# A two-layer attention, convolution and expert kernel: row statistics stored with the rows, interleaved band strips, and the tap scale moved into the signs

## The chip, the cores and the metric

The kernel runs on one core of one Trainium2 chip. The metric is the device time of one execution in microseconds. Every number below is from one chip; the profile is one execution taken by the hardware profiler.

## The reference

The input x has 16 images of 128 channels and 128 x 128 pixels. Four operators follow one another, each added to x after a layer norm over the 128 channels of a pixel:

1. a linear attention: queries and keys are projected, normalised and turned into exponentials of 128 random features; `out = ctx * qp * d_inv * 0.1` ("queries" and "keys" below);
2. a mixture of experts: of each image, 64 experts pick the 8 pixels with the highest gate score, two matrix products with a GELU between them, and the result is scattered back;
3. a depthwise 3 x 3 convolution, which is where most of the change lies:

```
xq, wq = sign(x), sign(weight)
out = dwconv(xq, weight, channels) + dwconv(x, wq, channels)
```

4. a second mixture of experts like the first.

## The kernel before

**Stages.** They follow each other in time: `band_tables` (a table of tap values and a zero fill in DRAM), `keys`, `queries` (writes the rows x1, one row of 128 channels per pixel), `experts` layer 0 (gathers 64 x 128 rows by indirect DMA, adds the result, scatters the rows back), `convolve` (reads x1, writes x3), `experts` layer 1, `to_channels`.

**The convolution as matrix products.** An image lies in SBUF as `X[x, parity, y, c]`, the pixel column x on the partitions. A vertical neighbour is a shift along y in the free dimension; a horizontal neighbour is a shift across partitions, and is done by TensorE with a 128 x 128 band matrix as the stationary operand that holds three taps on its three diagonals. For each channel there are 9 such matrices (`kind` 0: signs of the taps in bf16, 1 and 2: high and low half of the taps in f16; times three `dy`), and 12 matmuls of 127 or 128 columns: two parts of the normalised input against kind 0, the signs of the input against kinds 1 and 2. Two channels make a unit, two units a chunk of four channels, 32 chunks an image.

**Where the band matrices come from.** `band_tables` fills 39 MB of DRAM with zeros (32 DMAs on ACT's queue, L1524) and ACT waits for them at L1525; during `keys` SP writes the taps of channel c into its matrices with one strided DMA per step (`write_band`, L1539 to L1544, called in L226). In `convolve` SP loads one unit at a time (L1654): 128 partitions by two channels by 9 matrices of 132 columns, into a ring of four buffers `band`. The weights of a matmul are 128 adjacent elements of it (L1685).

**The order of work in `convolve`.** Every engine runs its own loop over the chunks u, and semaphores join them (`until`). For chunk u, POOL normalises (L1936 subtracts the mean, L1938 multiplies by rstd; X is read with a stride of a whole row of channels), ACT makes the high part and the signs (L1735, L1736), DVE the low part (L1874), PE does the 48 matmuls (L1686), and DVE adds the result to X, one instruction per channel, since each channel has its own scale `unscale` (L1820). POOL runs three chunks ahead, ACT and DVE two. Between these the previous image is drained in 16 pairs of 8 rows: row statistics (L1829), rstd by a power on POOL (L1952), scaling (L1750 on ACT, L1945 on POOL), turning (L1696), gate score (L1704), copies (L1742, L1759), the best eight (L1881, L1887), store to x3 (L1773) and then load of the next image's rows into the place freed (L1781). For the next image DVE takes row statistics of every row it loads (L1850), works out mean and variance (L1857 to L1867), and POOL takes the power -0.5 (L1956), four times per image.

**Queries.** PE, ACT and DVE form a row tile; one step later DVE takes its statistics (L610), and POOL turns them into rstd in seven small instructions (L629 to L640) for the gate score, and divides (L649). SP stores the 128 channels of each row (L814).

**Experts layer 0.** Its last block is a loop over images on DVE; `finish` adds the experts' outputs to the gathered rows `G` (L1395), and POOL scatters them (L1347).

## Time and profile before

| | us |
|---|---|
| three runs | 9522.05, 9526.78, 9535.74; median 9526.78 |
| the profiled execution, its time | 9537.82 |
| the profiled execution, its span | 9536.2 |

The page gives for the whole span: PE busy 80%, DVE 78%, POOL 68%, ACT 54%. A share over the whole span is an average over stages of different kinds, so it is to be read by stage; the granted TensorE clock (PEclk, tenths of full speed) and the DMA share stand beside it:

```profile
## 2 busy tenths in 40 slices
PE   4999999989899999989457587877877888367676
PEld 3888888888888888888446466666666666256444
DVE  4999999989898898989714689989989989615322
ACT  2666666678888888888400155445445445300122
POOL 2777777767777777777421698888888889322443
PEclk9999999999999999999756799999999999756666
DMA  5222222223333333333133699899898898232899
```

A slice is 238 us. The first nine are keys, the next ten queries, then two and a half of experts, the thirteen in which DMA stands at 8 or 9 are the convolution.

### The profile page before, as it was taken

How to read it: one execution, taken by the hardware profiler on the slowest of the kernel's cores; microseconds unless marked ns; L12 is line 12 of the kernel's file. 1: busy time of each engine (PE TensorE's matmuls, PEld its weight loads, DVE VectorE, ACT ScalarE, POOL GpSimd, SP SyncE). 2: the span in 40 equal slices, each digit the busy share in tenths (PEclk: the TensorE clock that was granted, in tenths of full speed). 3: DMA queues.
4: the chain of work that ended last, by engine and by line, in shares of the span. 5: the costliest groups of instructions: out<-in, count | busy, mean ns of one | idle time of the engine just before them, and what ended most of it. 6: DMA issues, size and time to landing. Idle time of an engine off the chain costs nothing. (4 is left out here: it accounts for less than half of the span.)

```text
span 9536.2 us, 227064 instructions
## 1 busy us (share of the span) xinstructions
PE 7608.3 (80%) x63295; PEld 6796.0 (71%) x63295; DVE 7432.4 (78%) x22922; ACT 5111.4 (54%) x14354; POOL 6520.8 (68%) x8672
## 2 busy tenths in 40 slices
PE   4999999989899999989457587877877888367676
PEld 3888888888888888888446466666666666256444
DVE  4999999989898898989714689989989989615322
ACT  2666666678888888888400155445445445300122
POOL 2777777767777777777421698888888889322443
PEclk9999999999999999999756799999999999756666
DMA  5222222223333333333133699899898898232899
GB/s 214 75 75 71 75 75 71 75 77 105 100 105 99 103 103 104 102 103 105 44 85 90 236 325 310 306 322 313 305 319 313 306 321 306 96 91 83 346 400 384
DMA packets 1039338, 1701.80 MB, mean 178 GB/s; under 512 B 224241, under 2 KB 554609, under 8 KB 1001329
## 3 DMA queue, kind: packets, MB, share of 16 engines
q1 hardware_dynamic: 906864, 1232.71, 39.5%
q10 hardware_dynamic: 82432, 308.59, 8.8%
q0 software_dynamic: 49152, 151.04, 4.1%
q8 instruction: 266, 4.36, 0.2%
q14 instruction: 624, 5.10, 0.2%
HBM read 1238.83 MB, written 452.04 MB: 177 GB/s over the span
## 5 line engine op out<-in xcount | busy, mean ns | idle before, releaser
L1686 PE MATMUL ps_conv<-cv_parts,cv_band 128*128 128x127 f16 (+1 forms) x12288 | 1519.8, 228 | 311.5 <-DMA cv_band<-bands 191.4
L1686 PE MATMUL ps_conv<-cv_signs,cv_band 128*128 128x127 f16 (+1 forms) x12288 | 1516.0, 227 | 5.5 <-issue 5.5
L1686 PEld LDWEIGHTS ps_conv<-cv_parts,cv_band 128*128 128x128 bf16 x12288 | 1002.1, 102 | 513.1 <-issue 221.7
L1686 PEld LDWEIGHTS ps_conv<-cv_signs,cv_band 128*128 128x128 f16 x12288 | 998.8, 102 | 6.1 <-issue 6.1
L845 PE MATMUL ps_queries<-ctx,qa_qt 128*128 (+1 forms) x4096 | 834.5, 349 | 191.9 <-ACT qa_qt L900 113.1
L1820 DVE SCALAR_TENSOR_TENSOR cv_x<-ps_conv,unscale,cv_x 128x128 f32<-128x128 f32 x2048 | 836.1, 478 | 174.0 <-PE ps_conv L1686 153.9
L1735 ACT ACTIVATE cv_parts<-cv_norm 128x512 f16<-128x512 f32 x512 | 322.8, 631 | 1181.8 <-POOL cv_norm L1938 1174.7
L845 PEld LDWEIGHTS ps_queries<-ctx,qa_qt 128*128 128x128 f32 x4096 | 683.4, 196 | 296.6 <-issue 137.5
L1936 POOL TENSOR_TENSOR cv_norm<-cv_x,cv_mean 128x512 f32<-128x512 f32 x512 | 790.5, 1544 | 98.2 <-DVE cv_parts L1874 80.6
L886 ACT ACTIVATE qa_qp<-qa_qb,qa_bias,qa_sc 128x128 f32<-128x128 f32 x2048 | 841.9, 491 | 9.2 <-POOL qa_bias L980 9.2
L248 PE MATMUL ps_keys<-wk,ka_x 128*128 128x192 f32 x4096 | 841.8, 328 | 0.0
L309 ACT ACTIVATE ka_kp<-ka_kb,ka_bias,ka_sc 128x128 f32<-128x128 f32 x2048 | 841.5, 485 | 0.0
L951 DVE SCALAR_TENSOR_TENSOR qa_qb<-ps_queries,qa_rs,bq 128x192 f32<-128x192 f32 x2048 | 710.1, 409 | 85.9 <-PE ps_queries L835 78.7
L835 PE MATMUL ps_queries<-wq,qa_x 128*128 128x192 f32 x4096 | 757.8, 328 | 7.8 <-DMA qa_x<-in_x 5.3
L344 DVE SCALAR_TENSOR_TENSOR ka_kb<-ps_keys,ka_rs,bk 128x192 f32<-128x192 f32 x2048 | 744.7, 409 | 7.8 <-PE ps_keys L248 3.2
L1938 POOL TENSOR_TENSOR cv_norm<-cv_norm,cv_rs 128x512 f32<-128x512 f32 x512 | 719.2, 1405 | 40.2
L259 PE MATMUL ps_keys<-ka_kp,ka_xt 128*128 128x129 f32 x4096 | 645.6, 281 | 104.5 <-ACT ka_kp L309 104.4
L936 DVE SCALAR_TENSOR_TENSOR qa_x<-ps_queries,qa_dinv,qa_x 128x192 f32<-128x192 f32 x2048 | 704.2, 406 | 0.1
L259 PEld LDWEIGHTS ps_keys<-ka_kp,ka_xt 128*128 128x128 f32 x4096 | 576.3, 192 | 140.5 <-issue 77.6
L835 PEld LDWEIGHTS ps_queries<-wq,qa_x 128*128 128x128 f32 x4096 | 660.3, 192 | 11.2 <-DMA qa_x<-in_x 5.6
L895 ACT COPY qa_x<-ps_queries 128x384 f32<-128x384 f32 x1024 | 439.2, 480 | 399.8 <-PE ps_queries L860 250.7
L248 PEld LDWEIGHTS ps_keys<-wk,ka_x 128*128 128x128 f32 x4096 | 643.9, 191 | 0.2
(286 smaller groups left out, 21246.5 us busy)
## 6 DMA issues: line engine op xcount, KB each, us to landing
cv_band<-bands SPq DMA_DIRECT2D x1024, 594.0 KB, 6.0
ka_x<-in_x SPq DMA_DIRECT2D x128, 1024.0 KB, 4.8
qa_x<-in_x SPq DMA_DIRECT2D x128, 1024.0 KB, 5.1
x_rows<-qa_x SPq DMA_DIRECT2D x512, 256.0 KB, 2.3
cv_x<-x_rows ACTq DMA_DIRECT2D x256, 512.0 KB, 6.3
x_rows<-cv_x ACTq DMA_DIRECT2D x256, 512.0 KB, 6.8
tc_x<-x_rows SPq DMA_DIRECT2D x512, 256.0 KB, 9.0
out<-tc_o POOLq DMA_DIRECT2D x512, 256.0 KB, 6.2
```

Source lines behind the costliest of these rows:

```text
L248: last = nc.tensor.matmul(ps[:, u % 4, 192 * e:192 * e + 192], x[:, s, 128 * t:128 * t + 128], k.wk[:, :], start=True, stop=True)
L259: last = nc.tensor.matmul(ps[:, 6 + s % 2, 0:129], xt[:, s, t, 0:128], kp[:, s % 2, t, :], start=t == 0, stop=t == T - 1)
L309: last = nc.scalar.activation(kp[:, s % 2, t, 0:128], kb[:, s, t, 64:192], ACT.Exp, bias=bias[:, s, t:t + 1], scale=sc[:, s, t:t + 1])
L344: last = v.scalar_tensor_tensor(kb[:, s, t, :], ps[:, u % 4, 192 * e:192 * e + 192], rs[:, s, t:t + 1], k.bk[:, :], ALU.mult, ALU.add)
L835: last = nc.tensor.matmul(ps[:, e, 192 * a:192 * a + 192], x[:, c, 128 * tt:128 * tt + 128], k.wq[:, :], start=True, stop=True)
L845: last = nc.tensor.matmul(ps[:, 4 + e, 193 * a:193 * a + 193], qt[:, s2 % 2, 128 * t:128 * t + 128], k.ctx[:, bass.ds(i2 // 2, 1), :].rear ...
L886: last = nc.scalar.activation(qp[:, s2 % 2, t, :], qb[:, s2 % 8, t, 64:192], ACT.Exp, bias=bias[:, h, tt:tt + 1], scale=sc[:, h, tt:tt + 1])
L951: last = nc.vector.scalar_tensor_tensor(qb[:, s % 8, t, :], ps[:, e, 192 * a:192 * a + 192], rs[:, tt:tt + 1], k.bq[:, :], ALU.mult, ALU.add)
L1686: last = nc.tensor.matmul(out[:, to], weights.bitcast(BF16) if kind == 0 else weights, moving, start=dy == 1 and step == 0, stop=dy == 2 a ...
L1820: last = v.scalar_tensor_tensor(X[:, q, :, c], ps[:, u % 4, 128 * n:128 * n + 128], k.unscale[:, c:c + 1], X[:, q, :, c], ALU.mult, ALU.add)
L1936: gp.tensor_tensor(norm[:, u % 2, :, :], x, by_row[0], ALU.subtract).then_inc(made.sem, 1)
L1938: gp.tensor_tensor(norm[:, u % 2, :, :], norm[:, u % 2, :, :], by_row[1], ALU.mult).then_inc(made.sem, 1)
```

## The change

- **Row statistics with the rows.** Rows of x1 become 130 wide (`R1`): element 0 is twice the mean, element 1 the variance plus 1e-5, then the channels. `queries` writes them on POOL with one more small instruction per tile, and SP stores a tile one step later, when they are there. `experts` layer 0 recomputes them for the rows that it changes. `convolve` no longer takes statistics on load; DVE forms rstd from the stored variance by a bit trick and three Newton rounds, twice per image; POOL's power L1956 goes.
- **Interleaved band strips.** A unit's 18 matrices lie interleaved: `band[x, unit, column, matrix]`. In DRAM there is one block of 32 x 34 columns per unit, 2.6 MB for all, made in `band_tables` with one DMA. The four buffers are zeroed once; a unit is then four DMAs, one per block of 32 rows on the diagonal. The weights of a matmul are 128 elements that lie 18 elements apart.
- **The scale carried by the signs.** ACT writes the signs to `plain` and then, in four more instructions of one channel each, multiplies them by the channel's scale; the tap signs are no longer scaled, so one constant 2^-12 serves all channels and DVE adds four channels in one instruction.

The diff, cut to what the prediction speaks of:

```
@@ keys, SP
-                        write_band(sp, k, i * LAP + s)
@@ row_deviation (POOL, queries)
+    gp.tensor_tensor(rows[:, :, 0], bn[:, :, 1], bn[:, :, 4], ALU.add)
     gp.tensor_tensor(w[:, 0, :], bn[:, :, 1], bn[:, :, 4], ALU.subtract).then_inc(g.dev.sem, 1)
...
-    gp.tensor_tensor(w[:, 1, :], w[:, 0, :], w[:, 3, :], ALU.add).then_inc(g.dev.sem, 1)
+    gp.tensor_tensor(rows[:, :, 1], w[:, 0, :], w[:, 3, :], ALU.add).then_inc(g.dev.sem, 1)
@@ queries, SP
-                    if live(RO):
+                    if live(RO + ST):
...
+                        until(sp, g.rn.dev, i, 8 * (s - RO - ST) + 6)
+                        settle(sp)
@@ experts, finish(b), layer 0
+                            for q in range(4):
+                                last = v.bn_stats(bn[:, 4 * b + q, :], G[:, 4 * b + q, wide_row])
+                            last.then_inc(rowed, 1)
+                            dve.wait_ge(rowed, 4 * b + 2)
+                            v.tensor_tensor(G[:, 4 * b:4 * b + 4, 0], s4[:, :, 1], s4[:, :, 4], ALU.add)
+                            v.tensor_tensor(w4[:, 0, :], s4[:, :, 1], s4[:, :, 4], ALU.subtract)
+                            v.scalar_tensor_tensor(w4[:, 1, :], s4[:, :, 2], 1e-5 * C, s4[:, :, 5], ALU.add, ALU.add).then_inc(rowed, 1)
+                            dve.wait_ge(rowed, 4 * b + 3)
+                            v.scalar_tensor_tensor(w4[:, 2, :], w4[:, 0, :], 0.25, w4[:, 0, :], ALU.mult, ALU.mult).then_inc(rowed, 1)
+                            dve.wait_ge(rowed, 4 * b + 4)
+                            v.scalar_tensor_tensor(G[:, 4 * b:4 * b + 4, 1], w4[:, 1, :], 1.0 / C, w4[:, 2, :], ALU.mult, ALU.add) \
+                                .then_inc(added, 1)
@@ constants
-BAND = W + 4
-RECORD = 152576
-FILLS = 32
+MATS = 2 * TAPS
+BLOCK = 32
+STRIP = (BLOCK + 2) * MATS
+RECORD = 20480
+FILLS = 8
@@ band_tables, ACT
-                act.wait_ge(k.zeroed, 16 * FILLS)
@@ band_tables, SP
+                for h in range(2):
+                    sp.dma_start(unit_rows.rearrange("u (d h m) -> u d h m", d=3, h=2)[:, :, h, :],
+                                 tap_rows.rearrange("(u h) (d m) -> u h d m", h=2, d=3)[:, h, :, :],
+                                 allow_slow_non_contiguous=True).then_inc(spread, 16)
+                sp.wait_ge(spread, 48)
+                sp.wait_ge(zeroed, 16 * FILLS)
+                shifted = k.bands[:, 0:BLOCK * (STRIP + MATS)].rearrange("u (r e) -> r u e", r=BLOCK)
+                sp.dma_start(shifted[:, :, 0:3 * MATS], unit_rows.rearrange("(a u) e -> a u e", a=1)
+                             .broadcast_to([BLOCK, UNITS, 3 * MATS]), allow_slow_non_contiguous=True).then_inc(k.banded, 16)
@@ convolve, set-up
+                nc.vector.memset(band[:, :, :, :], 0.0)
@@ convolve, SP
-                    sp.dma_start(band[:, unit % 4, :, :], k.bands[2 * unit:2 * unit + 2, 0:128 * TAPS * BAND]
-                                 .rearrange("c (x r) -> x c r", r=TAPS * BAND)).then_inc(band_in[unit % 4], 16)
+                    for block in range(128 // BLOCK):
+                        rows, first = slice(BLOCK * block, BLOCK * block + BLOCK), BLOCK * block
+                        sp.dma_start(band[rows, unit % 4, first:first + BLOCK + 2, :].rearrange("r q m -> r (q m)"),
+                                     k.bands[unit, 0:BLOCK * STRIP].rearrange("(r e) -> r e", r=BLOCK)).then_inc(band_in[unit % 4], 16)
@@ convolve, PE
-                                    weights = band[:, unit % 4, n, BAND * m + 2:BAND * m + 2 + W]
+                                    weights = band[:, unit % 4, 1:1 + W, TAPS * n + 3 * kind + dy]
@@ convolve, ACT
-                        nc.scalar.activation(signs[:, u % 4, :, :], norm[:, u % 2, :, :], ACT.Sign).then_inc(high.sem, 1)
+                        until(act, signed, b, u)
+                        nc.scalar.activation(plain[:, :, :], norm[:, u % 2, :, :], ACT.Sign).then_inc(high.sem, 1)
+                        until(act, high, b, u + 1)
+                        for n in range(4):
+                            c = 4 * u + n
+                            last = nc.scalar.activation(signs[:, u % 4, n, :], plain[:, n, :], ACT.Copy, scale=k.tap_scale[:, c:c + 1])
+                        last.then_inc(signed.sem, 1)
@@ convolve, DVE
-                        for n in range(4):
-                            c = 4 * u + n
-                            last = v.scalar_tensor_tensor(X[:, q, :, c], ps[:, u % 4, 128 * n:128 * n + 128], k.unscale[:, c:c + 1],
-                                                          X[:, q, :, c], ALU.mult, ALU.add)
-                        last.then_inc(added.sem, 1)
+                        x = X[:, q, :, 2 + 4 * u:2 + 4 * u + 4].rearrange("p y c -> p c y")
+                        v.scalar_tensor_tensor(x, ps[:, u % 4, :].rearrange("p (c y) -> p c y", c=4), 2.0 ** -12, x, ALU.mult, ALU.add) \
+                            .then_inc(added.sem, 1)
-                    def statistics2(pair):
-                    def deviation2(batch):
...
+                        for pair in range(8 * half, 8 * half + 8):
+                            dve.wait_ge(x_in[pair], (i + 2) * 16)
+                        m, y = mean[:, q, rows], rs2[:, q, rows]
+                        v.tensor_scalar(m, X[:, q, rows, 0], 0.5, None, ALU.mult)
+                        done(v.tensor_scalar(v2[:, :], X[:, q, rows, 1], 9e-6, None, ALU.subtract))
+                        done(v.tensor_scalar(bits[:, :], v2[:, :].bitcast(U32), 1, None, ALU.logical_shift_right))
+                        done(v.tensor_copy(guess[:, :], bits[:, :]))
+                        done(v.tensor_scalar(y.bitcast(U32), guess[:, :], -1.0, float(0x5F3759DF), ALU.mult, ALU.add))
+                        for _ in range(ROUNDS):
+                            done(v.scalar_tensor_tensor(w2[:, 0, :], v2[:, :], -0.5, y, ALU.mult, ALU.mult))
+                            done(v.tensor_tensor(w2[:, 1, :], w2[:, 0, :], y, ALU.mult))
+                            done(v.scalar_tensor_tensor(y, w2[:, 1, :], 1.5, y, ALU.add, ALU.mult))
@@ convolve, POOL
-                    def root2(batch):
...
```

`X` is `[128, 2, 128, 130]` after the change, so the stride with which L1936 and L1820 walk over it goes from 512 to 520 bytes, and a store to x3 leaves out two elements in each row of it.

## Rows read from the trace of the kernel before

**Rows 1.** Windows: length, busy of PE PEld DVE ACT POOL, clock, DMA share, GB/s

```profile
2000.00:4680.00 2680.00, 2434.12 (x17413) 2309.24 (x17412) 2381.70 (x7074) 2224.63 (x8032) 2018.92 (x5120) 0.96 0.32 101
5300.00:8250.00 2950.00, 2299.15 (x27648) 1932.15 (x27648) 2574.28 (x7848) 1433.10 (x2968) 2540.34 (x1472) 0.93 0.87 304
...
7680.00:7860.00 180.00, 145.52 (x1769) 123.29 (x1768) 164.12 (x504) 91.31 (x190) 161.06 (x95) 0.94 0.91 319
```

**Rows 2.** One instruction per image of ACT's queue: duration min/median/max, first and last start

```profile
L1769 ACTq FUSED_REGOPS  x14: 37/37/37, 5659.6 to 7987.2; - x14
```

**Rows 3.** Waits in 5600 to 7900: us in total, times, longest

```profile
ACT cv_parts L1735 <- POOL cv_norm L1938: 761.6, 267, 11.3
PE ps_conv L1686 <- DMA cv_band<-bands: 140.5, 152, 4.1
```

**Rows 4.** Timeline of the start: start us, duration us

```profile
29.33 0.33 SPq L1532 DMA_DIRECT2D tap_rows<-bd_table  x1
123.97 1.78 DVE L208 MEMSET acc<- 128x2064 f32 x1 [94.48 <-PEq L1464]
```

**Rows 5.** Groups by form in 5600 to 7900: busy us, mean ns | idle before

```profile
L1936 POOL TENSOR_TENSOR cv_norm<-cv_x,cv_mean 128x512 f32<-128x512 f32 x412 | 637.1, 1546 | 74.4 <-DVE cv_parts L1874 56.8 <-ACT cv_signs L1736 12.1 <-issue 5.5
L1956 POOL TENSOR_TENSOR cv_rs<-cv_v,cv_power 128x32 f32<-128x32 f32 x51 | 276.8, 5428 | 87.8 <-DVE cv_v L1867 87.8
L1945 POOL TENSOR_TENSOR cv_xr<-cv_x,cv_rs 128x512 f32<-128x512 f32 x205 | 235.1, 1147 | 0.0
```

**Rows 6.** Timeline, DVE and ACT instructions in convolve and experts

```profile
6499.82 1.63 DVE L1850 BATCH_NORM_STATS2 cv_bn<-cv_x 128x6 f32<-128x128 f32 x8
6501.37 1.66 DVE L1820 SCALAR_TENSOR_TENSOR cv_x<-ps_conv,unscale,cv_x 128x128 f32<-128x128 f32 x4
6501.93 1.27 ACT L1750 ACTIVATE cv_xr<-cv_x,cv_rs 128x128 f32<-128x128 f32 x4
...
5203.21 0.69 DVE L1395 TENSOR_TENSOR e_G<-e_ps,e_G 128x512 f32<-128x512 f32 x1
5211.38 0.69 DVE L1395 TENSOR_TENSOR e_G<-e_ps,e_G 128x512 f32<-128x512 f32 x1
```

**Rows 7.** Timeline: last step of a deviation, first normalisation

```profile
5316.91 0.19 DVE L1867 SCALAR_TENSOR_TENSOR cv_v<-cv_w 128x32 f32<-128x32 f32 x1
5344.26 1.51 POOL L1936 TENSOR_TENSOR cv_norm<-cv_x,cv_mean 128x512 f32<-128x512 f32 x1
```

**Rows 8.** Timeline of PE: matmul groups of two, turning, scoring

```profile
6502.49 1.04 PE L1696 MATMUL ps_conv<-ident,cv_xr 128*128 128x128 f32 x8
6503.37 0.28 PE L1686 MATMUL ps_conv<-cv_parts,cv_band 128*128 128x128 f16 x2
6505.95 0.28 PE L1686 MATMUL ps_conv<-cv_signs,cv_band 128*128 128x127 f16 x2
6508.28 1.94 PE L1704 MATMUL ps_conv<-cv_xt,cv_wgate 128*128 128x512 f32 x4
6515.09 0.42 PE L1686 MATMUL ps_conv<-cv_parts,cv_band 128*128 128x128 f16 x2
6516.37 0.42 PE L1686 MATMUL ps_conv<-cv_parts,cv_band 128*128 128x128 f16 x2
```

**Rows 9.** Weight loads: duration ns min/median/max; rows*columns of the array, form

```profile
L1686 PEld LDWEIGHTS ps_conv<-cv_signs,cv_band x12288: 95/98/152, 5349.3 to 8154.6; 128*128 128x128 f16 x199
L1246 PEld LDWEIGHTS e_ps<-e_W,e_hg x1024: 102/151/151, 4904.4 to 8695.4; 128*16 128x16 f32 x171
L1370 PEld LDWEIGHTS e_ps<-e_part,e_same x1024: 186/192/338, 5154.3 to 8841.0; 128*128 128x128 f32 x171
```

**Rows 10.** Band loads on SP's queue: duration ns, and the first four, us

```profile
L1654 SPq DMA_DIRECT2D cv_band<-bands x1024: 367/368/1914, 5302.3 to 8146.5; - x171
5302.32 2.14 SPq L1654 DMA_DIRECT2D cv_band<-bands  x4
```

**Rows 11.** Timeline: a small POOL instruction in queries

```profile
3000.08 0.20 POOL L629 TENSOR_TENSOR g_var<-g_bn 128x4 f32<-128x4 f32 x1
```

More of the change, by code:

```diff
@@ L20 @@
 E, HID = 64, 512
+R1 = C + 2
 K_AMP = 6.0 ** 0.5
@@ L609, in tile_statistics @@
 def tile_statistics(nc, g, s, t, rows):
-    last = nc.vector.bn_stats(g.bn[:, s % 4, t, :], rows[:, t, 0:C])
+    last = nc.vector.bn_stats(g.bn[:, s % 4, t, :], rows[:, t, 2:R1])
     if t == 3:
@@ L618, in row_statistics, with row_deviation @@
         tile_statistics(nc, g, s, t, rows)
-def row_deviation(nc, pool, g, k, i, s):
+def row_deviation(nc, pool, g, k, i, s, rows):
     gp = nc.gpsimd
@@ L1014, in experts @@
     NG = 4 * nb
+    width = (R1, C)[layer]
+    wide_row = slice(width - C, width)
     with ExitStack() as scope:
@@ L1523, in _ @@
                 for n in range(FILLS):
-                    act.dma_start(k.bands.rearrange("c (n e) -> c n e", n=FILLS)[:, n, :], zero[:, :]).then_inc(k.zeroed, 16)
-                act.wait_ge(k.zeroed, 16 * FILLS)
+                    act.dma_start(k.bands.rearrange("c (n e) -> c n e", n=FILLS)[:, n, :], zero[:, :]).then_inc(zeroed, 16)
             @block.sync
@@ L1567, in sb @@
             return scope.enter_context(nc.sbuf_tensor(name, shape, dt))
-        X = sb("cv_x", [128, 2, 128, C])
+        X = sb("cv_x", [128, 2, 128, R1])
         norm = sb("cv_norm", [128, 2, 4, 128])
         parts = sb("cv_parts", [128, 4, 2, 4, 128], F16)
-        signs = sb("cv_signs", [128, 4, 4, 128], F16)
-        band = sb("cv_band", [128, 4, 2, TAPS * BAND], F16)
+        plain = sb("cv_plain", [128, 4, 128], BF16)
+        signs = sb("cv_signs", [128, 4, 4, 128], BF16)
+        band = sb("cv_band", [128, 4, W + 2, MATS], F16)
         xr = sb("cv_xr", [128, 2, 8, C])
@@ L1749, in scale @@
                             at = 8 * (pair % 2) + y
-                            last = nc.scalar.activation(xr[:, pair % 2, y, :], X[:, 1 - par, 8 * pair + y, :], ACT.Copy,
+                            last = nc.scalar.activation(xr[:, pair % 2, y, :], X[:, 1 - par, 8 * pair + y, 2:R1], ACT.Copy,
                                                         scale=rs3[:, (pair // 2) % 2, at:at + 1])
@@ L1810, in _ @@
             def _(dve):
-                for f in (low, added, stats3, dev3, best, stats2, dev2):
+                for f in (low, added, stats3, dev3, best, root2):
                     f.prime(dve)
@@ L1828, in statistics3 @@
                         for y in range(8):
-                            last = v.bn_stats(bn3[:, q, 8 * (pair % 2) + y, :], X[:, 1 - par, 8 * pair + y, :])
+                            last = v.bn_stats(bn3[:, q, 8 * (pair % 2) + y, :], X[:, 1 - par, 8 * pair + y, 2:R1])
                         last.then_inc(stats3.sem, 1)
@@ new lines, in roots2, with done @@
+                    def roots2(half):
+                        rows, q = slice(64 * half, 64 * half + 64), 1 - par
+                        n = ROOT_STEPS * half
+                        def done(made):
+                            nonlocal n
+                            n += 1
+                            made.then_inc(root2.sem, 1)
+                            until(dve, root2, i + 1, n)
+                        for pair in range(8 * half, 8 * half + 8):
[10 more added lines that the diff above has]
+                            done(v.scalar_tensor_tensor(y, w2[:, 1, :], 1.5, y, ALU.add, ALU.mult))
@@ L1922, in _ @@
             def _(pool):
-                for f in (made, pow3, scaled_p, pow2):
+                for f in (made, pow3, scaled_p):
                     f.prime(pool)
@@ L1968, in body @@
                                     root3(pair // 2)
-                        if load_live:
-                            for pair in pairs_at(u, STAT_LAG):
-                                if pair % 4 == 3:
-                                    root2(pair // 4)
                 blocks(pool, body)
```

134 lines of the change are left out of this document (56 added, 78 removed).

## The prediction

> **What bounds the kernel now.** I read the page's slices first: they show where each stage lies and that no stage has one idle-free engine throughout. Then windows by stage. In the convolution, 2950 us of the 9536, DVE is busy 2574, POOL 2540, PE 2299, and the DMA engines 87% of the time; ACT has 1433 [rows 1]. A window of 180 us in its steady part says the same: DVE 164, POOL 161, PE 146, ACT 91, DMA 0.91 [rows 1]. The reader should see that four resources are nearly full and none is alone, so a gain on one of them moves the time only as far as the next one allows. One instruction that runs once per image starts 14 times from 5659.6 to 7987.2 us [rows 2]: 2327.6 / 13 = 179.0 us per image. The busiest engine fills 164 of 180 us, 91%; the rest is lost where in-order queues wait for one another. The waits say which way the chain runs: ACT stands before L1735 for POOL's normalisation, 762 us in all, and PE waits for bands 140 us in 2300 [rows 3], 11 us per image. So POOL and DVE set the pace and the band DMA adds stalls to it.
>
> The start is different: between the last step of the tables at 29.33 us and the first instruction of `keys` at 123.97 nothing computes, DVE stands 94.48 us at the end of the block [rows 4]. ACT is waiting there for the zero fill.
>
> **The change, part by part.**
>
> *Start.* 39 MB of zeros become 2.6 MB, one fifteenth of the 95 us in which they drain: 6 us. In its place the path has three small DMAs, tap rows, then two rearrangements side by side, and the wait for the zeros; the strided write of the strips is issued and not waited for. Two landings follow one another behind 29.33; a small DMA on an idle queue should take some 2 us, and beside the fill up to 8, an estimate, so the block ends between 34 and 46. I take 40: 123.97 - 40 = 84 us saved (78 to 90). This stall is on the path of everything, so it counts in full. `write_band` in `keys` sat on SP's queue, which otherwise waits for PE; I take nothing for it.
>
> *Queries.* POOL gets one more instruction of four columns per tile, 0.20 us at most [rows 11], 512 times: 102 us of POOL, which is busy 2019 of 2680 us where PE is busy 2434 [rows 1]. PE covers it. If the cover fails it costs those 102 us; if the queue on POOL only delays a few handovers it costs some. SP stores one step of 5.2 us (2680 / 512) later and waits for POOL; behind it in SP's queue are the loads of x, issued several steps ahead. I take +4 us (0 to 102).
>
> *Experts layer 0.* `finish` on DVE gets four row statistics at 1.63 / 8 = 0.204 us [rows 6], five small instructions at 0.19 [rows 7], and three waits of about 0.04. That is 0.82 + 0.95 - overlap = about 1.75 us per image. From one L1395 to the next are 8.17 us [rows 6], and DVE's queue is full in them, so 16 x 1.75 = 28 us on the path (20 to 32).
>
> *Stage start of the convolution.* The first normalisation starts at 5344.26, behind four batches of statistics of which the last but three ended at 5316.91 with L1867 [rows 7]. 16 loads, then 26 small steps in place of it: first normalisation about 14 us earlier. Zeroing the band buffers adds about 4. Net -10 (-18 to 0).
>
> *DVE, per image.* Gone: 128 row statistics x 0.204 = 26 us [rows 6], and 24 small instructions. Added: 26 small instructions that each wait for the one before, 26 x 0.22 = 6 us, as much as what goes. The additions: 32 x 1.66 us now [rows 6]. The new one does 512 elements at once. Bounds: 0.69 us for 512 elements with one operand in PSUM and nothing strided [rows 6], and 1.66 if the elements cost all of it. Fixed cost is saved three times, the stride is not; I take 1.2, nearer the upper row since that one has the same strides: 32 x 0.46 = 15 us. DVE: 164 - 26 - 15 = 123 us.
>
> *POOL, per image.* Four powers x 5.43 us go [rows 5]: 161 - 22 = 139 us. Its walk over X has 520 bytes of stride for 512; nothing in the trace tells them apart, I take no change.
>
> *ACT, per image.* The signs keep their instruction; four copies with a scale are added, like L1750, 1.27 us for four [rows 6], plus about 0.1 for the wait on the signs: 32 x 1.37 = 44 us. 91 + 44 = 135, and ACT issues 32 DMAs per image which the page does not count as busy, about 0.37 each: 12. So 147 us, now the fullest. Bounds: below, half of it, if two-byte data count for half (-22); above, 32 x 1.7 = 54 (+10), if the wait on the signs costs 0.4 and not 0.1.
>
> *Band DMA.* 594 KB per unit become four times 39 KB; X's traffic stays. From 0.91 busy about half is left, and the 11 us of band waits per image should go. But SP issues four DMAs per unit instead of one. One takes 0.368 us, and the first four back to back 2.14 us with what stands between them [rows 10]. 64 x 2.14 = 137 us per image: under ACT's 147, and hidden by the ring of four units. The stores to x3 now break into pieces of 512 bytes; three steps lie between a store and the load that waits for it.
>
> *PE, per image.* 48 matmuls span 6503.37 to 6505.95 plus one pair: 56 ns each. 1536 x 0.056 = 86 us; 16 turnings of 1.04 and 16 scorings of 1.94 add 48 [rows 8]. With clock dips about 139 us. All this holds if weights that lie 36 bytes apart load as fast as adjacent ones, which no row shows. What the rows do show: at the lower clock, the longest durations, an f16 load of 128 columns takes 152 ns, an f32 load of 16 columns 151, an f32 load of 128 columns 338 [rows 9]. The f32 column costs (338 - 151) / 112 = 1.67 ns, so 16 of them cost 27 and 124 are fixed; the 128 f16 columns cost 28 ns together, 0.22 each, about four columns in one clock of 0.83 ns. So the weight load has room: 28 ns of reading at 1.2 GHz against a matmul pitch of 107, (6516.37 - 6515.09) / 12 [rows 8]. At the upper clock the pitch is 56. A strided read may cost twice as much and still hide.
>
> The Trainium skill, "TensorE: Matmul & The Clock Gate", section "Weight-path perf modes", says that a load of 128 non-f32 weights is read in four chunks of 32 columns at once, packed or strided; the 28 ns agree with it, and by it nothing changes for PE. "Advanced Engine Details and Errata" of the same skill, section "SBUF Cachelines", says that accesses which each hit another 16-byte line pay a penalty, and no two of these weights share a line; by that rule the load grows, which is the second rival below.
>
> From outside PE, the nearest rows of a stride: POOL takes 1546 ns over X with a stride and 1147 without [rows 5], 0.78 ns per element. If 128 columns pay that one after another, a load grows by 100 ns, to 28 + 100 less what overlaps: pitch 107 to 128 instead of 56. If the four chunks pay it side by side, 25 ns, and it hides. I take the hidden end, because the load's time now says that four columns are read together, but only just.
>
> *Sum.* Fullest engine 147 (ACT), POOL 139, PE 139, SP 137, DVE 123. With today's fill of 91% to 94%: 147 / 0.94 = 156 us per image. 179 - 156 = 23, times 16 images = 368 us. Against the profiled execution's own 9537.8 us: -84 (start) - 368 - 10 + 28 + 4 = -430, so 9108. The three runs' median lies 11 us lower: 9526.8 - 430 = 9097, say 9100 us.
>
> **Rivals.**
>
> *ACT is the new bound and loses time as well.* ACT's copies at 1.7 us per chunk and each chain signs, copies, matmul closed late: (91 + 54 + 12) / 0.91 = 172 us per image, 7 x 16 = 112 gained, with the -62 of the other terms 9527 - 174 = 9350. For it: ACT is where L1735, L1742 and L1759 all queue. Against: ACT runs two chunks ahead, and waits 762 us for POOL now.
>
> *The strided weights slow every matmul (slower).* Place: L1686. Price: the pitch goes from 56 to about 110 ns. PE: 1536 x 0.110 = 169, + 48 + 5 of waits = 222 us per image, 43 x 16 = +688; with the other terms +626, 10150 us. It decides once PE passes ACT, at a pitch of (156 - 53) / 1536 = 67 ns; the kernel is slower than before from (183 - 53) / 1536 = 85 ns. For it: DVE and POOL both pay for strides on the same memory. Against: the 28 ns above. If the array's lower activity also brought the lower clock, the 48 us of f32 work would double: another +700.
>
> *In between:* pitch 75 ns, 115 + 53 = 168 us per image, 9290.
>
> *The strips do not do what they are for.* The waits for bands go, but POOL's queue was the pace and its 22 us are all that is gained, at the same waste as now: 139 + 18 = 157 us per image. That gives the same time as my forecast, 9110, so only the lines tell them apart.
>
> **How the numbers follow.** The forecast (149 to 167 us per image, 8950 to 9280) 0.50; ACT's rival or the middle pitch, 9280 to 9500, 0.17; slow weights, 9900 to 10200 and above, 0.30; faster than 8950, 0.03. A difference of 0.2%, 19 us, is what can be told from none. Faster 0.68, the same 0.02, slower 0.30. The likeliest case's own range is 8950 to 9280; the range that leaves out less than 2 in 10 has to reach over both signs, 8950 to 10200.
>
> **What would show it.** First `keys` instruction near 40 us, not 124. One pair of matmuls in L1686 per 0.11 us as now and LDWEIGHTS of cv_band at 98 ns median: forecast; 0.2 us and over 150 ns: the slow rival. The once-per-image instruction 156 us apart. ACT fuller than POOL in a steady window, DMA share about half, no wait on cv_band among the large ones. L1820's successor 1.2 us. If SP's queue shows no idle time, the four issues are the bound. I am wrong if the period is over 170 with the pitch unchanged, or if the experts and queries stages grow by over 60 us together.

## The result, and the profile after

The changed kernel takes 9368.1 us (median of 4 runs, 9361.6 to 9372.2), the kernel before 9530.6 on the same chip (9522.1 to 9535.7, 4 runs): ratio 0.983, 95% interval 0.9819 to 0.9842. It is 162 us faster; the forecast was 430. The profiled execution has a span of 9366.2 us.

The stages, as marks of the two traces (before minus after, in time from the span's start): the first instruction of `keys` 81.7 us earlier, the first maximum of the experts' first stage, behind `queries`, 91.8 earlier, the start of the convolution's stage 67.5, its first normalisation 73.7, the end of the convolution 169.0, the end of the kernel 170. So what lies around the convolution gained about what the forecast gave it, and the convolution gained about 95 us where 368 were forecast.

The start, timeline of SyncE's queue and VectorE after (start us, duration us); it answers [rows 4]:

```profile
29.22 0.33 SPq L1558 DMA_DIRECT2D tap_rows<-bd_table  x1
34.15 1.82 SPq L1561 DMA_DIRECT2D unit_rows<-tap_rows  x2
40.59 0.56 SPq L1567 DMA_DIRECT2D bands<-unit_rows  x1
42.31 1.78 DVE L209 MEMSET acc<- 128x2064 f32 x1 [12.93 <-PEq L1492]
```

`keys` begins at 42.3, as forecast between 34 and 46 us; VectorE's wait there fell from 94.48 to 12.93 us.

The instruction that runs once per image (answers [rows 2]), and the same one in run e10, of which more below:

```profile
L1804 ACTq FUSED_REGOPS  x14: 37/37/37, 5570.0 to 7812.8; - x14
```

```profile
L1798 ACTq FUSED_REGOPS  x14: 37/37/37, 5535.3 to 7572.9; - x14
```

(7812.8 - 5570.0) / 13 = 172.5 us per image, 156.7 in e10. Before it was 179.0, the forecast 156. Every "per image" below is read so.

Windows of the steady part after (answers [rows 1]; length, busy us of PE PEld DVE ACT POOL, clock, DMA share, GB/s):

```profile
5680.00:5860.00 180.00, 154.55 (x1786) 133.51 (x1783) 135.38 (x282) 133.28 (x318) 140.61 (x90) 0.95 0.57 156
6220.00:6400.00 180.00, 154.50 (x1802) 133.08 (x1801) 137.79 (x276) 137.42 (x335) 148.27 (x95) 0.97 0.58 160
7500.00:7680.00 180.00, 151.83 (x1818) 132.64 (x1819) 138.70 (x289) 136.89 (x334) 148.47 (x96) 0.98 0.59 161
sum 540.00, PE 460.88 PEld 399.23 DVE 411.87 ACT 407.59 POOL 437.35; mean PE 153.63 PEld 133.08 DVE 137.29 ACT 135.86 POOL 145.78
```

No engine is full. The DMA share fell from 0.91 to 0.58, and times 172.5 / 180 the means are, per image, PE 147, POOL 140, DVE 132, ACT 130 us: the fullest fills 85% of its image. The question is what the engines wait for, so the waits come next (5600 to 7700; us in total, times, longest; answers [rows 3]):

```profile
DVE cv_x L1854 <- PE ps_conv L1715: 399.0, 197, 5.5
POOL cv_norm L1968 <- DVE cv_parts L1907: 268.6, 95, 6.9
ACT cv_parts L1764 <- POOL cv_norm L1970: 223.6, 174, 2.4
ACT cv_logits L1800 <- DVE cv_negmax L1921: 127.2, 24, 6.6
PE ps_conv L1725 <- ACT cv_xt L1777: 118.0, 87, 2.8
PE ps_conv L1715 <- DMA cv_band<-bands: 93.4, 93, 2.9
```

The first row is VectorE, busy 137 of 180 us, waiting for TensorE's results. ScalarE's 762 us of waiting for GpSimd fell to 224. In its place GpSimd waits for VectorE's remainder (L1907, the low part of the input), up to 6.9 us at a time, and VectorE's maximum holds up ScalarE's exponentials up to 6.6 us. The long ones are what to look for: something on VectorE blocks for that long. Groups of the same stretch (busy us, mean ns | idle before):

```profile
L1770 ACT ACTIVATE cv_signs<-cv_plain,tap_scale 128x128 bf16<-128x128 bf16 x1556 | 497.7, 390 | 12.7
L1854 DVE SCALAR_TENSOR_TENSOR cv_x<-ps_conv,cv_x 128x512 f32<-128x512 f32 x389 | 446.3, 1147 | 414.6 <-PE ps_conv L1715 399.0 <-issue 12.7
L1899 DVE SCALAR_TENSOR_TENSOR cv_w<-cv_v,cv_rs 128x64 f32<-128x64 f32 x72 | 47.5, 660 | 2.5
L1900 DVE TENSOR_TENSOR cv_w<-cv_w,cv_rs 128x64 f32<-128x64 f32 x72 | 42.3, 588 | 2.5
L1901 DVE SCALAR_TENSOR_TENSOR cv_rs<-cv_w,cv_rs 128x64 f32<-128x64 f32 x72 | 34.0, 472 | 2.5
L1895 DVE TENSOR_SCALAR cv_bits<-cv_v 128x64 uint32<-128x64 uint32 x24 | 20.2, 840 | 0.8
```

The added copies (128 x 0.320 = 41 us) and the addition (1.15 us) cost what was forecast. The roots don't: steps costed at 0.22 us take 0.47 to 0.84 on average. The weight loads after (duration ns min/median/max; answers [rows 9]):

```profile
L1715 PEld LDWEIGHTS ps_conv<-cv_signs,cv_band x12288: 139/148/168, 5276.1 to 7985.8; 128*128 128x128 f16 x199
```

The strips on SyncE's queue (the same columns; answers [rows 10]):

```profile
L1684 SPq DMA_DIRECT2D cv_band<-bands x4096: 302/421/2037, 5239.7 to 7982.0; - x196
DMA to landing us min/median/max: 1.6/2.0/7.3
```

Two groups of matmuls in TensorE's timeline (answer [rows 8]):

```profile
6502.95 0.29 PE L1715 MATMUL ps_conv<-cv_parts,cv_band 128*128 128x127 f16 x2
...
6503.32 0.29 PE L1715 MATMUL ps_conv<-cv_signs,cv_band 128*128 128x127 bf16 x2
```

A load of weights 36 bytes apart takes 148 ns in place of 98; six matmuls apart are (6503.32 - 6502.95) / 6 = 62 ns each, before 56. That is 1536 x 6.4 ns = 10 us of TensorE per image.

### The profile page after: what moved, and what is told of

Same layout as the page of the kernel before. It is cut to its first block and busy times, and to the rows that moved or that the text cites. A ratio compares the mean times of both kernels' runs of the same rounds, so it can differ in the third digit from the quotient of the medians.

```text
span 9366.2 us, 230394 instructions
## 1 busy us (share of the span) xinstructions
PE 7653.4 (82%) x63295; PEld 6892.7 (74%) x63295; DVE 6973.6 (74%) x19546; ACT 5755.2 (61%) x16402; POOL 6255.8 (67%) x9120
## 5 line engine op out<-in xcount | busy, mean ns | idle before, releaser
L1715 PE MATMUL ps_conv<-cv_parts,cv_band 128*128 128x127 f16 (+1 forms) x12288 | 1612.2, 230 | 256.2 <-DMA cv_band<-bands 144.7
L1715 PEld LDWEIGHTS ps_conv<-cv_parts,cv_band 128*128 128x128 bf16 x12288 | 1336.2, 149 | 417.8 <-issue 218.4
L1715 PE MATMUL ps_conv<-cv_signs,cv_band 128*128 128x127 bf16 (+1 forms) x12288 | 1604.6, 229 | 0.0
L1715 PEld LDWEIGHTS ps_conv<-cv_signs,cv_band 128*128 128x128 f16 x12288 | 1310.2, 149 | 0.0
L1968 POOL TENSOR_TENSOR cv_norm<-cv_x,cv_mean 128x512 f32<-128x512 f32 x512 | 819.0, 1600 | 418.5 <-DVE cv_parts L1907 355.2
L1854 DVE SCALAR_TENSOR_TENSOR cv_x<-ps_conv,cv_x 128x512 f32<-128x512 f32 x512 | 588.2, 1149 | 562.4 <-PE ps_conv L1715 546.1
L1770 ACT ACTIVATE cv_signs<-cv_plain,tap_scale 128x128 bf16<-128x128 bf16 x2048 | 655.1, 390 | 16.7
```

Of the source, the lines that this page charges most:

```text
L1715: last = nc.tensor.matmul(out[:, to], weights.bitcast(BF16) if kind == 0 else weights, moving, start=dy == 1 and step == 0, stop=dy == 2 a ...
L1968: gp.tensor_tensor(norm[:, u % 2, :, :], x, by_row[0], ALU.subtract).then_inc(made.sem, 1)
```

## The experiments

All changes are against the changed kernel unless said; "gain" is against its 9368.1 us. The kernel before took 9527.6 to 9537.8 us on the chips of the other runs, so times of different groups compare to within about 5 us.

**e1: adjacent weights.** As many weights are read, at other addresses and all as f16, so the sums are wrong.

```
- weights = band[:, unit % 4, 1:1 + W, TAPS * n + 3 * kind + dy]
+ weights = (the 128 elements from 128 * (TAPS * n + 3 * kind + dy) on)
```

> The changed kernel with one edit: the 128 weights of a matmul are adjacent elements of the same buffer instead of 18 apart, all read as f16. The sums of the convolution are therefore wrong; only the time is meant. Theory S (the strided weights slow PE, and PE sets the pace): the pitch falls from 62.4 to 56 ns, 1536 x 6.4 = 10 us per image, period 172.5 to about 163, time 9368 - 155 = 9210. Rival Q (PE has slack, the pace comes from ACT's longer queue): pitch falls too, but PE only waits longer, period 170 to 172.5, time 9330 to 9368.

Measured 9345.6 us, gain 23; 171.1 us per image. TensorE's work fell by 5 us per 180, its wait for the bands rose from 93 to 136 us. The stride is a real cost and a small one.

**e2: no scaled copies.**

```
- plain = Sign(norm); signs[n] = plain[n] * tap_scale[c]   (4 copies)
+ signs = Sign(norm)
```

> The changed kernel without ACT's four scaled copies per chunk: the signs go straight to PE and are not scaled, so the output is wrong by the scale. DVE still adds four channels at once. Rival Q (ACT's queue sets the pace, it lost 44 us per image of room): PE's waits for cv_xt (12 us per image) go, period 172.5 to 158, time about 9140. Theory S (PE's own work sets it): ACT falls to about 91 us of work per image and waits instead, period 168 to 172, time 9300 to 9368.

Measured 9307.7, gain 60; 168.5 us per image. ScalarE is not the bound: over a quarter of its work off (136 to 99 us per 180) gives 4 us of the image.

**e3: both.**

> Both edits of the two runs before together: adjacent weights read as f16, and no scaled copies on ACT (output wrong for both reasons). If the two effects are separate they add up: about 148 to 155 us per image. If one engine alone is the pace, this is no better than the better of the two. If POOL and DVE (140 and 132 us of work) hold the floor, it stays above 150: time 9000 to 9100.

Measured 9266.5, gain 102; 166.1 us per image. None of its three expectations was met. The two add up (6.4 us of the image against 1.4 + 4.0), and most of the gap to 156 is still there.

**e4: row statistics and strips only.** The scale is back in VectorE's four additions, the scaled copies go.

```
- v.scalar_tensor_tensor(x (4 channels), ps, 2.0 ** -12, x, ...)
+ four of v.scalar_tensor_tensor(X[:, q, :, 2 + c], ps, tap_scale[:, c], ...)
```

> The changed kernel with its second part undone: row statistics and strips stay, but ACT makes no scaled copies, the tap signs carry the inverse scale as before and DVE adds channel by channel with a scale each. It computes the reference. Rival Q (the copies on ACT cost more than the joint addition saves on DVE): faster than the changed kernel, 9200 to 9300. Theory S: DVE gets 16 us per image back (131 to about 147) and equals PE, period 173 to 176, time 9370 to 9430.

Measured 9349.4, gain 19; 172.2 us per image. So signs that carry the scale give nothing here and cost some 19 us: what VectorE saves (149 to 137 us per 180) ScalarE pays (96 to 136). Little of the 19 us lies in the steady part, whose period is the same within 0.3 us; where the rest lies was not found.

**e5 to e8: the root chains.** e5 leaves the Newton rounds out (`ROUNDS = 0`). A turn is VectorE's pass for one chunk u; the changed kernel has its two chains of 13 steps in turns 15 and 25. e7 makes one chain of 128 columns of the two of 64, and spreads its 13 steps over turns 24 to 27. e8 is e4 with that chain. e6 issues one strip transfer in four.

> The changed kernel with the three Newton rounds of the roots left out (13 dependent steps for each half image become 4; the scales are then rough, which is all that is left out). In the changed kernel the roots' small DVE operations take 14.5 us of an image (the forecast had 6), GpSimd's normalising waits 20 us of an image for DVE's remainder, and ScalarE's sum of exponentials waits 9 us for DVE's maximum. Theory A, the missing gain sits in DVE's root chains, which stand in front of a remainder and of a maximum and hold up GpSimd and ScalarE: 10 us of DVE's 14.5 go, and the period of an image falls by 7 to 12 us from 172.5, the whole to 9180 to 9260 us. Rival B, TensorE's slower pitch and its waits for others set the period, and DVE's stops only move the wait: 9340 to 9370 us. Rival C, every engine gives a little, since no ring is deep enough: some 2 to 4 us of an image, 9300 to 9340 us.

> The changed kernel with one root chain of 128 columns for an image in place of two of 64, its 13 steps spread over four turns of the loop (5 at u = 24, 3 at 25, 2 at 26, 3 at 27) in place of 13 in one turn: half of the small operations, and never more than five in front of a remainder. Nothing is left out. Theory A: it gives back most of what leaving the Newton rounds out gives, 5 to 10 us of an image, 9210 to 9290 us. Rival B: 9350 to 9370 us, as the changed kernel. Rival C: 2 to 3 us of an image, 9320 to 9340 us.

> The version with the row statistics and the strips alone (four additions of one channel each on DVE, no scaled copies on ScalarE: 9349 us) with that one spread root chain. Nothing is left out. DVE is busier here (149 of 180 us) than in the changed kernel (137), so Theory A, DVE's chains are what holds it up, expects at least as much as on the changed kernel: 9190 to 9270 us. Rival B: 9340 to 9350 us. Rival C: 9300 to 9320 us.

> The changed kernel with only the first of a unit's four strip transfers (the weights of the other 96 partitions stay zero: that part of the sum is left out; TensorE does the same matmuls). TensorE waits 93 us of 2100 for the bands, some 7.7 us of an image, and SyncE issues four transfers of 0.30 to 0.42 us a unit of 2.7 us. Rival B of the other run, the strips' issuing and landing set part of the period: 7 us of an image less, 9255 us. Theory A: TensorE's wait for the bands is the remainder of waits elsewhere, and the time moves to its wait for GpSimd's and DVE's parts: 9340 to 9365 us.

Measured: e5 9265.7 (gain 102, 165.9 us per image), e7 9263.9 (gain 104, 165.4), e8 9236.6 (132 against the changed kernel, 113 against e4), e6 9303.9 (gain 64, 170.4). The roots are the largest piece of the missing gain, 7.1 us of each image. e6 lies between its two expectations: the strips cost 2.1 us of an image and not 7. That e5 and e7 give the same, although e5 removes 10 us of steps per image (124 us of the Newton lines in 12.2 images) and e7 only some 2.5, is what the next three runs look into.

**e16 to e18: length, count or place of the chains.**

```
e16:  both chains of 64, steps 5, 3, 2, 3 in turns 15 to 18 and 24 to 27
e17:  one chain of 128, all 13 steps in turn 25
e18:  both chains uncut, in turns 25 and 27   (changed kernel: 15 and 25)
```

> The changed kernel with its two root chains of 64 columns kept, 26 steps an image as they are, but each spread over four turns (5, 3, 2 and 3 steps, from u = 15 and from u = 24). Nothing is left out. Run e7 (one chain, spread) and run e5 (4 of 13 steps) both gave some 103 us. If what costs is the uninterrupted length of a chain in front of a remainder, this gives nearly the same: 9260 to 9290 us. If what costs is DVE's work and the count of steps, nothing changes: 9350 to 9370 us.

> One chain of 128 columns, as in e7, but all 13 steps in one turn, at u = 25, where the second chain of the changed kernel stands. Nothing is left out. If length is what costs: one block of some 12 us in place of two of 7, 9310 to 9360 us. If the count of steps is: as e7, 9260 to 9275 us.

> The changed kernel with its two root chains of 13 uninterrupted steps as they are, but the first moved from u = 15 to u = 25 and the second from u = 25 to u = 27. Nothing is left out. In the changed kernel the turn from one addition at u = 15 to the next takes 13.7 us where the other variants with gain have 4.6 to 5.1, and the turns 27 to 31 take 1.6 to 4.8 us, since nothing of the image before is left to do in them. e16 (first chain spread over turns 15 to 18) gave nothing, e17 (one chain at 25) gave 100 us. If the place is what costs, this gives as much as e17: 9265 to 9290 us. If the number of steps is: 9350 to 9370 us.

Measured: e16 9358.7 (172.2 us per image), e17 9268.5 (165.6), e18 9309.8 (168.5). The theory that the uninterrupted length costs falls: a spread first chain gives nothing, an unspread single one everything. The time from one addition to the next, by turn, averaged over six images (from the starts of the additions in the timeline), shows where it goes:

```
turn                    15   16   17   18   19   20   21   22  sum    25   27
changed kernel        13.7  5.5  3.9  3.2  7.2  7.0  6.2  5.6  52.3   9.8  1.6
e16                    8.0  9.2  4.5  7.8  4.0  4.2  8.1  5.7  51.5   7.1  4.8
e17                    4.6  7.2  5.7  4.8  5.6  4.6  7.2  5.6  45.3  10.4  1.6
e18                    4.7  7.1  5.6  4.8  5.6  4.6  7.2  5.6  45.2   9.8  7.7
```

The 7.0 us between the changed kernel and e17 in turns 15 to 22 are the 6.9 us between their images. A whole chain at turn 25 costs nothing that shows in the period: e17 has it and takes 165.6 us, e7 spreads it and takes 165.4. That is the answer to e5 and e7 as well: with its short chains e5 needs 5.1 us in turn 15 and 45.2 in turns 15 to 22, as e17.

e18 met neither of its expectations, and lies between them. With all 26 steps kept, moving the two chains gives 172.5 - 168.5 = 4.0 us of an image; its second chain, now at turn 27, costs 6.1 us there, and 168.5 - 165.6 = 2.9 us of the image against the one chain of e17. So of the 6.9 us some 4 come back by other places alone, and some 3 only with one chain in place of two. Turns 1 to 26 still finish the image before, and of the 9.1 us that turn 15 stops, turns 16 to 22 make up 2.1.

Why a chain takes that long is in the timeline of a first chain, changed kernel, GpSimd and VectorE's steps:

```profile
6357.59 1.60 POOL L1968 TENSOR_TENSOR cv_norm<-cv_x,cv_mean 128x512 f32<-128x512 f32 x1
6357.71 1.56 DVE L1899 SCALAR_TENSOR_TENSOR cv_w<-cv_v,cv_rs 128x64 f32<-128x64 f32 x1
6359.27 1.27 POOL L1970 TENSOR_TENSOR cv_norm<-cv_norm,cv_rs 128x512 f32<-128x512 f32 x1
6359.30 1.31 DVE L1900 TENSOR_TENSOR cv_w<-cv_w,cv_rs 128x64 f32<-128x64 f32 x1
6360.49 1.04 POOL L1977 TENSOR_TENSOR cv_xr<-cv_x,cv_rs 128x512 f32<-128x512 f32 x1
6360.65 0.97 DVE L1901 SCALAR_TENSOR_TENSOR cv_rs<-cv_w,cv_rs 128x64 f32<-128x64 f32 x1
...
6365.53 0.23 DVE L1899 SCALAR_TENSOR_TENSOR cv_w<-cv_v,cv_rs 128x64 f32<-128x64 f32 x1
6365.79 0.23 DVE L1900 TENSOR_TENSOR cv_w<-cv_w,cv_rs 128x64 f32<-128x64 f32 x1
```

and in a chain of e17:

```profile
6210.55 1.72 POOL L1965 TENSOR_TENSOR cv_norm<-cv_x,cv_mean 128x512 f32<-128x512 f32 x1 [1.82 <-DVE cv_parts L1905]
6210.83 1.52 DVE L1884 TENSOR_SCALAR cv_w<-cv_v 128x128 uint32<-128x128 uint32 x1
6212.35 1.28 POOL L1967 TENSOR_TENSOR cv_norm<-cv_norm,cv_rs 128x512 f32<-128x512 f32 x1
6212.39 1.33 DVE L1885 CAST cv_w<-cv_w 128x128 f32<-128x128 uint32 x1
6213.75 0.23 DVE L1886 TENSOR_SCALAR cv_rs<-cv_w 128x128 uint32<-128x128 f32 x1
6214.01 0.29 DVE L1888 SCALAR_TENSOR_TENSOR cv_w<-cv_v,cv_rs 128x128 f32<-128x128 f32 x1
6214.34 0.29 DVE L1889 TENSOR_TENSOR cv_w<-cv_w,cv_rs 128x128 f32<-128x128 f32 x1
6214.66 0.29 DVE L1890 SCALAR_TENSOR_TENSOR cv_rs<-cv_w,cv_rs 128x128 f32<-128x128 f32 x1
```

A step of 0.23 us that starts beside a GpSimd instruction ends with that instruction: 1.56 beside 1.60, 1.31 beside 1.27, 0.97 beside 1.04. The next step meets GpSimd's next instruction. Only when GpSimd has run out of work, because it waits for the remainder that stands behind the chain, do the steps run at 0.23 or 0.29. By the Trainium skill, "SBUF — State Buffer", section "SBUF: two separate sides", VectorE with two inputs in SBUF and GpSimd hold one shared port pair in turn, each for its whole instruction; the trace agrees for the two-input steps, and the addition, which has one input in PSUM, stays at 1.15 us. Two steps with one input were stretched in the same way in e17, to 1.52 and 1.33 us, while three of them ran at 0.20 us in the changed kernel (6357.02 to 6357.68) beside the end of GpSimd's power (L1984). No run has the chains without GpSimd's work beside them. In the changed kernel the lines L1895 to L1901 take 8.5 us per image more than at 0.20 to 0.23 us a step (6 x (0.43 + 0.36 + 0.24) + 2 x (0.64 + 0.28 + 0.23)).

**e9: the row statistics undone in the convolution.** VectorE takes the statistics of the loaded rows again and GpSimd the powers; strips, scaled signs and the wide rows stay.

> The changed kernel with the convolution's part of the row statistics undone: DVE takes the statistics of the loaded rows again (16 groups of eight bn_stats an image), GpSimd raises them to the power again; the strips, the signs that carry the scale and the wide rows stay. Nothing is left out. By the rows of before, this puts 22 us of an image back on GpSimd (139.7 to some 162) and some 32 us less the roots' 14.5 on DVE (131.6 to some 149). If the row statistics give what the forecast gave them in this stage, GpSimd is the bound again near 172 to 179 us an image: 9370 to 9480 us. The rival that DVE's root chains eat all that GpSimd gains: no slower than the changed kernel, 9360 us or less.

Measured 9542.2 us, ratio to before 1.0013 (1.0004 to 1.0023), 184.1 us per image, slower than either expectation. GpSimd is the fullest engine with 154 of 180 us, 86%, so the low fill is there without the root chains as well. The row statistics give 184.1 - 172.5 = 11.6 us of an image, more than all of the convolution's gain; strips and scaled signs without them cost 184.1 - 179.0 = 5.1. What these pay back is the start.

**e10: every suspect at once**: e1, e2, e6 and e7.

> The changed kernel with every suspect taken away at once: one spread root chain, one strip transfer in four, adjacent weights, no scaled copies (the sums are wrong and three quarters of the bands and the scale are left out; the count of matmuls, DVE's and GpSimd's work stay). Each alone gave -104, -64, -28 and -66 us. If they are separate costs, they add to some -260: 9110 us, the forecast's 156 us of an image. If they share one cause, the looseness between the engines, they add to far less, -150 to -200: 9170 to 9220 us, and GpSimd at 140 of 163 us is the bound that is left.

Measured 9108.6 us, 156.7 us per image. The four add up: 1.4 + 4.0 + 2.1 + 7.1 = 14.6 of the 15.8 us between 172.5 and 156.7. They are separate costs and not one looseness. Sum and mean of three windows of e10:

```profile
sum 540.00, PE 461.97 PEld 397.97 DVE 449.85 ACT 300.10 POOL 456.54; mean PE 153.99 PEld 132.66 DVE 149.95 ACT 100.03 POOL 152.18
```

Even here the fullest engine has 154 of 180 us, 86%. That the period comes out as the forecast's 156 is luck: TensorE has 153.99 x 156.7 / 180 = 134 us of work in it, not 147.

**e11, e12, e14: what a strip costs.** e11 is e7 with `BLOCK = 64`: two transfers a unit, twice the bytes. e12 is e8 with it. e14 issues all four, of 8 partitions each.

> The changed kernel with the one spread root chain (9264 us), and strips of 64 partitions: two transfers of 152 KB a unit in place of four of 38 KB. Nothing is left out. SyncE's queue waits for TensorE only 243 of 2000 us now, the rest is issuing; this halves the issues and doubles the bytes of the bands (121 to 243 MB in 2000 us). If issuing is what makes TensorE wait for bands, it gives up to the 64 us of one strip in four less what the bytes cost: 9200 to 9240 us. If landing or the DMA engines' share counts, it is no faster: 9265 to 9330 us. The start may cost 5 to 20 us more, since four times as much of the table is zeroed.

> The version with row statistics and strips alone (four additions on DVE, no scaled copies) and the one spread root chain (9237 us), with strips of 64 partitions as well. Nothing is left out. If issuing is the limit: 9170 to 9215 us. If bytes are: 9240 to 9300 us.

> The changed kernel with all four transfers of a unit issued, but of 8 partitions each in place of 32 (a quarter of the bytes; the other partitions' weights stay zero: that part of the sum is left out). One transfer in four gave -64 us and two wide ones -20 us in the convolution (+48 at the start). If the number of issues on SyncE's queue is what counts: no gain, 9355 to 9370 us. If the bytes and their landing count: as much as one strip in four, 9300 to 9315 us.

Measured: e14 9307.3 us, as e6 (9303.9): four issues of 9.6 KB each cost no more than one of 38 KB. TensorE's wait for bands all but goes in both. But e14's issues are also shorter, 0.295 us at the median against 0.421, and SyncE's queue, which waits for TensorE only 338 of 2000 us in the changed kernel, does so 729. e11 took 9290.5, 27 more than e7: 164.4 us per image against 165.4, but the first normalisation at 5323.0 against 5274.4 us, since four times the table is zeroed. In it TensorE's wait for bands falls from 82 to 28 us in 2100, and the queue's for TensorE rises from 243 to 861 in 2000, although twice the bytes move. e12 took 9281.0 against 9236.6: the later start again, with 163.6 us per image against 163.7.

So the 60 us are neither the count of issues by itself (e14) nor the bytes by themselves (e11). What is left is the time that SyncE's queue spends on a unit, 4 x 0.42 us in the changed kernel, 4 x 0.30 in e14, 2 x 0.59 in e11, 0.30 in e6, with each transfer's landing behind it; no run separates these two.

**e13: the strips undone, row statistics kept**: e8 with the full bands of before.

> The version of run e8 (row statistics, strips, one spread root chain, no scaled copies: 9237 us) with the strips undone: the full bands of before, built and zeroed as before, one transfer of 600 KB a unit, adjacent weights. Nothing is left out. The start is again some 84 us longer. Theory S, the strips cost the convolution more than they give it (pitch 56 to 62 ns, four issues a unit): the convolution gets 3 to 8 us an image faster, and the whole ends at 9200 to 9280 us. Rival, the forecast's view, a DMA share over 0.9 holds TensorE up again: the convolution slower or the same, 9320 to 9420 us.

Measured 9284.5 us, 162.1 us per image against 163.7 in e8, the first normalisation 78 us later (5337.7 against 5259.5). Windows of e13:

```profile
6220.00:6400.00 180.00, 156.06 (x1941) 131.50 (x1939) 158.01 (x402) 102.41 (x213) 154.22 (x99) 0.97 1.00 354
```

A DMA share of 1.00, and an image 1.6 us shorter than with the strips at 0.6: the full share, which the forecast took for a cause of stalls, costs here no more than the strips with their strided weights do. The strips are worth having, by 48 us, for the start alone.

**e15: a better version.** e8 with all eight rows of a pair scaled on ScalarE and none on GpSimd.

```
- for y in range(4): nc.scalar.activation(xr[:, ..., y, :], ...)     gp.tensor_tensor(xr[:, ..., 4:8, :], ...)
+ for y in range(8): nc.scalar.activation(xr[:, ..., y, :], ...)
```

> The version of run e8 (9237 us) with all eight rows of a pair scaled on ScalarE, none on GpSimd: 16 x 1.08 = 17 us of an image less on GpSimd (150 of 180 us busy), 64 x 0.32 to 0.40 = 20 to 26 us more on ScalarE (99 of 180). Nothing is left out. If GpSimd is the next bound: 3 to 6 us an image, 9140 to 9190 us. If ScalarE's longer turn in front of the splits costs as much as GpSimd gains: 9220 to 9260 us.

Measured 9179.0 us (9172.7 to 9186.5), ratio 0.9626 (0.9609 to 0.9642), 159.7 us per image: 189 us under the changed kernel and 354 under the one before, with nothing left out. Its window:

```profile
5680.00:5860.00 180.00, 164.62 (x1951) 144.75 (x1949) 147.53 (x378) 115.46 (x263) 130.23 (x78) 0.95 0.59 159
```

TensorE is at 91% here (mean of three windows 163 us), the highest fill of all runs. Whether that is GpSimd's queue or the fewer instructions for VectorE to meet is not separated.

## Why the prediction was wrong

*The direction and, but for the queries, the terms outside the convolution held.* Start 84 forecast, 82 measured. Experts 28, 24 measured (91.8 - 67.5). Stage start 10, 6 measured. Queries had the wrong sign: 10 us gained where 4 lost were forecast (91.8 - 81.7); the 102 us of bound were covered. The band writes that left SyncE's queue in `keys` did not shorten `keys`: the first instruction behind it (L540 in both kernels) starts at 1991.9 and 1909.8 us, 82.1 earlier where `keys` began 81.7 earlier. The 10 us arise behind it, in `queries`; by what is open.

*In the convolution the terms of work were mostly right.* Per image: GpSimd 139 forecast, 140 measured. The addition 1.2, 1.15. The scaled copies 44 with their wait, 41 without it measured. The DMA share about half, 0.58. ScalarE 147 with its issues, 130 + 12 = 142. VectorE 123, 132 measured: the roots, "26 x 0.22 = 6 us", took 14.5 (176 us in 12.2 images). TensorE 139, 147 measured: the pitch 62.4 ns and not 56. "A strided read may cost twice as much and still hide" was nearly right: the load grew by 50 ns and 6 of them showed. The slow rival's threshold, 67 ns, was not reached. Holding 0.30 for that rival is what put the range's end at 10200. The trace agrees in sign with what the prediction cites from the Trainium skill, "Advanced Engine Details and Errata", section "SBUF Cachelines", and not with its reading of "TensorE: Matmul & The Clock Gate", section "Weight-path perf modes", by which nothing changes.

*The band waits did not go.* The prediction has "the 11 us of band waits per image should go". Of 140.5 us in 2300, 11 per image, 93.4 in 2100 are left, 7.7 per image.

*The step that failed is the last one, "with today's fill of 91% to 94%: 147 / 0.94 = 156 us".* The 147 is right by luck: it was ScalarE's, which has 142; TensorE, put at 139, is the engine with 147. It fills 85%: 147 / 0.85 = 172.5. The 94% stands in none of the rows, which show 164 of 180, 91%; by 91% the sum is 161.5 us and not 156. And the fill of before belonged to VectorE and GpSimd; it was carried over as a constant to a kernel in which other engines are the fullest. The runs name what was lost instead: 7.1 us of an image by the root chains (some 4 by their places, some 3 by there being two), 4.0 by the copies, 2.1 by the strips and 1.4 by the stride. Of these the stride is work and not a stop; without each of the other three TensorE's busy time rose from 154 of 180 us to 159 (e7), 157 (e2) and 156 (e6). Whether the copies cost by ScalarE's time or by standing between a sign and its matmul is not separated. A fill of 94% was reached in no run.

The root steps were also priced too low: the 0.22 us came from a row of the stage's start, ahead of the first normalisation, at 0.19 us [rows 7], and was used in the steady part, where GpSimd works beside them.

*The rivals.* "ACT is the new bound", 9350 us, had the time nearly right for a wrong reason: without the copies 60 us come back and not 250. "The strips do not do what they are for" was right in that row statistics carry the convolution's gain (e9) and full bands are no slower (e13), and wrong in its time and in that the waits for bands go. Of "I am wrong if the period is over 170 with the pitch unchanged", the period came, 172.5, with the pitch a tenth longer.

*What stays open:* 1.2 of the 15.8 us, the 10 us of the queries, what in the strips costs, and why the fill is still 86% once the four costs are gone.

## What to carry to other kernels

A fill is not a property of a kernel: when the fullest engine changes, ask of every in-order queue which stop stands in front of whom, and where in the loop there is slack to absorb it. A chain of small dependent steps belongs where the turns behind it make it up, here turn 25 and not 15, as one chain and not two, and is priced from a row in which GpSimd works at the same time. Undo each part of a combined change by itself: here one part carried the gain, one paid only at the start, and one cost a little.

## What the runs showed of the hardware

- A VectorE step of 64 f32 columns with both inputs in SBUF takes 0.23 us alone and 0.97 to 1.56 us beside a GpSimd instruction on 512 columns of 1.04 to 1.60 us, with which it ends.
- A load of 128 16-bit weights takes 98 ns adjacent and 148 ns 36 bytes apart; the pitch of the matmuls goes from 56 to 62.4 ns, so 50 ns of load cost 6.4 of pace (e1: 98 ns again with adjacent weights).
- A transfer on SyncE's queue takes 0.295 us of it at 9.6 KB, 0.421 at 38 KB and 0.590 at 148.5 KB (medians of e14, the changed kernel and e11).
- The stage ran at a DMA share of 1.00 with 162.1 us per image (e13, adjacent weights), against 163.7 with a share near 0.6 and weights 36 bytes apart (e8).
